# Adding the two expert results to each token: by VectorE after a load, or by accumulating transfers

### Which function is being tuned?

```
shared = silu(g) * u @ shared_down_w.T
shared = sigmoid(x @ shared_gate_w.T) * shared
probs = softmax(x @ gate_w.T)
top_w, top_i = top_k(probs, 2)            # two experts of eight, weights made to sum to 1
combine = zeros((T, E)).at[arange(T)[:, None], top_i].set(top_w)
ye = ...                                  # each expert's feed-forward result
out = einsum("teh,te->th", ye, combine) + shared
x = layernorm(x + out)
```

### What was edited?

The tile `yy`, its four loads and the eight additions of `picked_both` go. GpSimd issues four transfers that add what they bring to what lies at their destination. Each brings one pick of four tiles: for tiles 0 to 3 onto `acc` (shared result plus own row), for tiles 4 to 7 onto the token's own row in `x2x`. The second pick of a half waits until the first has landed. VectorE runs all steps of the shared expert first, then measures tiles 0 to 3, and then for each of tiles 4 to 7 adds the shared result and measures it.

```diff
@@ SyncE
-            for b in range(YB):
-                sp.wait_ge(s_sc[b], 16 * len(range(b, SLOT_TILES, YB)))
-            for i in range(TILES // 2):
-                load(yy[:, 2 * i:2 * i + 2],
-                     picked[4 * i * P:4 * (i + 1) * P].rearrange("(t p r) d -> p t r d", p=P, r=2), ld_y[i])
@@ GpSimd
             for i in range(SLOT_TILES):
                 from_slots(i)
+            for b in range(YB):
+                pool.wait_ge(s_sc[b], 16 * len(range(b, SLOT_TILES, YB)))
+            pool.wait_ge(s_fin3, TPC)
+            pool.wait_ge(s_xs, 16 * 2 * TILES)
+            for r in range(2):
+                for g in range(2):
+                    if r:
+                        pool.wait_ge(ld_y[g], 16)
+                    to = acc[:, 0:TPC] if g == 0 else x2x[:, TPC:, 0, 0:HID]
+                    rows = picked[8 * g * P:8 * (g + 1) * P].rearrange("(t p r) d -> p t r d", p=P, r=2)[:, :, r]
+                    nc.gpsimd.dma_start(to, rows, accum_op=ALU.add).then_inc(ld_y[2 * r + g], 16)
@@ VectorE
-            def picked_both(i):
-                ts = slice(2 * i, 2 * i + 2)
-                dve.wait_ge(ld_y[i], 16)
-                tt(acc[:, ts], yy[:, ts, 0], acc[:, ts] if i < 3 else x2x[:, ts, 0, 0:HID], ALU.add).then_inc(s_z3, 1)
-                dve.wait_ge(s_z3, 2 * i + 1)
-                tt(acc[:, ts], yy[:, ts, 1], acc[:, ts], ALU.add).then_inc(s_z3, 1)
-                dve.wait_ge(s_z3, 2 * i + 2)
...
-            for j in range(BEFORE, 2 * SFT + 1):
+            for j in range(BEFORE, NIT):
                 h(j)
+            dve.wait_ge(ld_y[2], 16)
+            for t in range(TPC):
+                stats(t)
+            dve.wait_ge(ld_y[3], 16)
             dve.wait_ge(s_dn, 2 * SFT)
-            for t in range(TPC, 6):
+            for t in range(TPC, TILES):
+                if t == 6:
+                    dve.wait_ge(s_dn, NIT)
                 gated(t)
-            h(2 * SFT + 1)
-            for i in range(4):
-                picked_both(i)
-                if i == 1:
-                    stats(0)
-                h(2 * SFT + 2 + i)
-            for t in range(1, 6):
-                stats(t)
-            dve.wait_ge(s_dn, NIT)
-            for t in range(6, TILES):
-                nc.vector.scalar_tensor_tensor(acc[:, t], ps_s[:, (t % TPC) * HID:(t % TPC + 1) * HID],
-                                               gate[:, t:t + 1], acc[:, t], ALU.mult, ALU.add).then_inc(s_fin3, 1)
                 dve.wait_ge(s_fin3, t + 1)
                 stats(t)
```

More of the change, by code:

```diff
@@ L263, in build @@
         acc = over("acc", [P, TILES, HID], "acc_lo")
-        yy = over("yy", [P, TILES, 2, HID], "wqup_lo")
         y_out = over("y_out", [P, TILES, HID], "wqup_lo", TILES * 2 * HID)
@@ L327, in build @@
         s_sc = [sem(f"s_sc{i}") for i in range(YB)]
-        s_fin3, s_z3, s_y3, s_ln3, s_rs3, s_yo, s_st = sem("s_fin3"), sem("s_z3"), sem("s_y3"), sem("s_ln3"), sem("s_rs3"), sem("s_yo"), sem("s_st")
+        s_fin3, s_y3, s_ln3, s_rs3, s_yo, s_st = sem("s_fin3"), sem("s_y3"), sem("s_ln3"), sem("s_rs3"), sem("s_yo"), sem("s_st")
         NIT = len(CHUNKS) * SFT
```

### What did one profiled run look like?

The page is one execution under the profiler, slowest core; times in us unless marked ns, Lnnn a source line. Parts: engine busy times, 40 slices in busy tenths (PEclk is TensorE's granted clock), DMA queues, the critical chain, the costliest instruction groups (busy, mean ns, idle before and its releaser), DMA issues.

```text
span 273.5 us, 6098 instructions
## 1 busy us (share of the span) xinstructions
PE 235.0 (86%) x1909; PEld 191.3 (70%) x1925; DVE 175.0 (64%) x408; ACT 165.1 (60%) x544; POOL 168.8 (62%) x187
## 2 busy tenths in 40 slices
PE   6999669797898878689965899999899999999950
PEld 2657456676677766578764687788699999998940
DVE  0357977849999797679688983687333333323781
ACT  2489875989788968688755433332355555552124
POOL 8384867787899697978966986570044444442044
PEclk9999999999999999999999999999999999999995
DMA  6980301208599976556059299323423433113704
GB/s 202 388 297 4 77 0 32 48 15 230 165 239 287 275 202 174 160 147 151 0 115 251 70 244 304 111 82 88 136 85 119 122 120 101 59 58 106 261 17 137
DMA packets 59438, 38.81 MB, mean 142 GB/s; under 512 B 35888, under 2 KB 55088, under 8 KB 59408
## 3 DMA queue, kind: packets, MB, share of 16 engines
q1 hardware_dynamic: 38928, 23.30, 29.8%
q10 hardware_dynamic: 18608, 9.89, 12.3%
q0 software_dynamic: 1872, 5.25, 5.4%
HBM read 18.05 MB, written 16.18 MB: 125 GB/s over the span
## 4 chain that ended last, share of the span: by engine, by line
PE 45%; DVE 18%; POOL 15%; ACT 12%; issue 6%; DMA 3%; ACTq 0%; SPq 0%; POOLq 0%; DVEq 0%
ACT junk L503 5%; PE ps_s L1031 5%; PE ps_p L1078 4%; PE ps_o L1078 3%; PE ps_q L1057 3%; PE ps_q L1058 3%; PE ps_q L1059 3%; PE ps_q L729 3%; ACT xT_sb L512 3%; DMA xT_sb<-xT_in 3%; PE ps_q L731 2%; PE ps_q L730 2%; DVE l_sb L1421 2%; POOL s_sb L1210 2%; POOL s_ex L1203 2%
## 5 line engine op out<-in xcount | busy, mean ns | idle before, releaser
L1261 POOL DMA_INDIRECT picked<-ye,xg x23 | 22.0, 958 | 42.8 <-ACT ye L668 42.5
L503 ACT ACTIVATE junk<-ps_q 128x128 f32<-128x128 f32 x128 | 33.8, 329 | 0.0
L503 ACT ACTIVATION_READ_ACCUMULATOR junk<-ps_q 128x1 f32 x128 | 31.9, 260 | 0.0
L1157 POOL TENSOR_TENSOR q_r<-q_r,nhalf 128x8 f32<-128x8 f32 x16 | 27.9, 1741 | 1.3
L1195 POOL TENSOR_TENSOR qs<-q_a,q_b 128x512 f32<-128x512 f32 x16 | 22.3, 1394 | 10.0 <-DVE q_b L1379 10.0
L492 ACT COPY qs<-ps_q 128x512 f32<-128x512 f32 x32 | 18.4, 593 | 12.5 <-PE ps_q L731 11.1
L1651 DVE TENSOR_TENSOR xg_lo<-ps_t,xg_hi 128x256 fp32r<-128x256 f32 x23 | 9.8, 424 | 24.4 <-ACT xg_hi L647 24.4
L1031 PE MATMUL ps_s<-sw_dn,s_sb 128*128 128x256 f32 (+1 forms) x96 | 24.3, 385 | 0.5 <-DVE s_sb L1640 0.3
L1210 POOL TENSOR_TENSOR s_sb<-s_ex,l_sb 128x512 f32<-128x512 f32 x16 | 18.4, 1149 | 9.4 <-DVE l_sb L1423 9.2
L1254 POOL DMA_INDIRECT slots<-x2x,row x16 | 17.5, 1096 | 9.4 <-DVE row L1518 5.5
L639 ACT ACTIVATE act_g<-ps_q 128x256 f32<-128x256 f32 (+3 forms) x18 | 8.2, 457 | 23.7 <-PE ps_q L731 23.7
(11 more groups left out here) (245 smaller groups left out, 719.4 us busy)
## 6 DMA issues: line engine op xcount, KB each, us to landing
slots<-pad ACTq DMA_DIRECT2D x8, 1024.0 KB, 4.9
vg<-vg_tok SPq DMA_DIRECT2D x32, 128.0 KB, 2.9
xg<-slots SPq DMA_DIRECT2D x23, 136.0 KB, 2.1
yy<-picked SPq DMA_DIRECT2D x4, 512.0 KB, 5.4
sw_raw<-wffn_in SPq DMA_DIRECT2D x6, 256.0 KB, 4.8
e_raw<-wffn_in SPq DMA_DIRECT2D x16, 88.0 KB
xT_sb<-xT_in SPq DMA_DIRECT2D x2, 512.0 KB, 5.7
w_raws<-w_qup_in SPq DMA_DIRECT2D x2, 512.0 KB, 8.2
```

Of the source, the lines that this page charges most:

```text
L503: nc.scalar.activation(junk[:, c % 2], ps_q[:, h * D:(h + 1) * D], ACT.Square, accum_out=q_ss[:, u % 2, h:h + 1]).then_inc(s_q_ss, 1)
L1157: return nc.gpsimd.tensor_tensor(dst, dst, nhalf[0:rows, 0:dst.shape[-1]], ALU.pow)
L1261: nc.gpsimd.indirect_dma_start(out=picked, out_offset=bass.IndirectOffsetOnAxis(ap=xg[:, i % XB, HID:HID + 1].bitcast(U32), axis=0), in_=y ...
```

### How fast was the old version?

| | before |
|---|---|
| median of 3 runs | 276.14 us (275.79 to 277.43) |
| profiled execution, its own time | 276.0 us |
| its span, first to last instruction | 273.5 us |
| mean granted TensorE clock | 0.986 |
| PE busy | 235.0 us (86%) |
| VectorE busy | 175.0 us (64%) |
| ScalarE busy | 165.1 us (60%) |
| GpSimd busy | 168.8 us (62%) |
| scatter of one slot tile (128 rows of 1 KB), on GpSimd | 958 ns, 23 times |
| `yy` from `picked`, four times | 512 KB each, 5.4 us from issue to landing |

### What did the forecast say?

The prediction took the last layer norm, not TensorE, to bound the end. Landing at 266.2 us plus 4.3 and 1.37 us put ScalarE at 271.9 instead of 269.75: +2.1 us, 278.3, raised to 279 us, range 274.3 to 287.

### What happened to the run time?

Run time went up by 1.7%.

| | before | after |
|---|---|---|
| first session, median | 276.32 us (275.79 to 277.43, 4 runs) | 280.9 us (279.52 to 282.19, 4 runs) |
| second session, median | 276.44 us (275.12 to 277.61, 19 runs) | 279.66 us (278.52 to 281.39, 4 runs) |
| ratio, first session | | 1.0172 (1.0129 to 1.0215) |
| ratio, second session | | 1.0125 (1.0054 to 1.0197) |
| profiled execution, its own time | 276.0 us | 280.79 us |

The medians come with the fastest and the slowest run. A ratio is estimated over the runs of its session and comes with its 95% interval, so it is not quite the quotient of the two medians. The change made the kernel slower by 1.2% in one session and 1.7% in the other; the two intervals together reach from 0.5% to 2.2%.

What follows compares the result with a forecast made beforehand.

Steps and rivals of the forecast that it cites:

- What bounds the end: At the kernel's end, the last layer norm sets the end, not TensorE; GpSimd works through four pairs of tiles.
- Where the transfers start: The four accumulating transfers start at 251.60 us, from where the plain loads are issued.
- The price of accumulation: On the 16 engines, each accumulating transfer reads its destination too: twice 5.8, 11.6 us of engine time.
- Preparation and waits: About 3 us for GpSimd's preparation and the waits, since the second pick waits until the first has landed.
- The landing: The last accumulating transfer lands near 251.6 + 14.6 = 266.2 us.
- What remains behind the landing: Four late tiles on VectorE, 1.08 us each, 4.3 us, then 1.37 us from GpSimd's last pair to ScalarE.
- The other side: If transfers land before 263.9 us, only tiles 6 and 7 are left after TensorE: about 274 us.

### Why was the prediction right, and where a step of it failed?

The prediction said 279 us, slower, with a range of 274.3 to 287 us. The kernel took 280.9 us in one session (before 276.32 us) and 279.66 us in another (before 276.44 us): slower by 1.7% (ratio 1.0172, 1.0129 to 1.0215) and by 1.2% (1.0125, 1.0054 to 1.0197).

**The main cause.** The four accumulating transfers keep the 16 DMA engines busy for 13.9 us, where plain loads of the same 2.10 MB took 5.8 us, so the last picks land 4.1 us after VectorE's last product of the shared expert instead of being added ahead of it. With the same four transfers overwriting instead of adding, the kernel took 277.31 us instead of 279.66 us on the same chip, their engine time fell to 6.2 us, and VectorE did not wait for them. That is 2.35 us of a loss of 3.2 us between the medians on that chip.

**A smaller second cause.** The change also moves VectorE's work: tile 0 is measured, and tiles 4 and 5 get their shared result, only behind the last product. This accounts for the rest. The kernel with overwriting transfers still took 0.87 us more than the kernel before on that chip. The kernel before with the new order alone, its plain loads kept, took 277.11 us against 276.3 us on another chip: 0.8 us, and by the interval of the ratio 0.5 to 1.8 us.

In the session before that one the loss was 4.6 us between the medians, of four runs each. Its 1.4 us more are not explained by these two parts. The ranges of the changed kernel in the two sessions overlap (279.52 to 282.19 us and 278.52 to 281.39 us).

Step by step:

- *What bounds the end.* The prediction took the last layer norm to set the end, not TensorE. Right: in all profiles the end follows GpSimd's last round, which starts 1.36 us before ScalarE's last start in the changed kernel, where the prediction used 1.37 us.
- *Where the transfers start.* The prediction let them start at 251.60 us, as the plain loads. That row shows only the last two of the four loads; the first was issued at 250.65 us, 2.55 us behind the start of the last scatter. In the changed kernel GpSimd's first issue came 253.94 - 250.86 = 3.08 us behind it, and the prediction had assumed 3.5 us.
- *The price of accumulation.* It was estimated as twice the engine time of the loads, 11.6 us, on the assumption that each transfer reads its destination too. Measured 13.9 and 13.5 us in two profiles, which is 2.3 to 2.4 times: this term was 1.9 to 2.3 us too small. With transfers made of 512 packets of 4 KB instead of 2,048 of 1 KB it was 12.1 us, against 6.2 us for the overwriting ones, whose packets had that size too although they read rows of 1 KB: a factor of 1.95. So a factor of about two remains with 4 KB packets, and the 1 KB pieces added 1.4 to 1.8 us. The runs show the factor, with mostly near 200 GB/s for adding and up to 460 GB/s for overwriting; that the second read makes it is only argued. The Trainium skill, Collectives: The Full Stack, "The bandwidth ceiling: the fold count and why AG ≠ RS ≠ AR", puts the half rate of a ring's reduce-scatter down to the two source reads of its addition and not to the cost of adding; this case's factor of 1.95 is of that size, and no run here separates the read from the addition.
- *Preparation and waits.* 3 us were added for GpSimd's preparation and for the second pick's wait for the first. From the first issue to VectorE's start on tile 4 it was 15.2 us in one profile and 16.1 us in the other. What is left of that beside the engines' busy time is 15.2 - 13.9 = 1.3 us and 16.1 - 13.5 = 2.6 us. The wait is not what cost: with the second picks sent to rows that nobody reads, so that they wait for nothing, the kernel took 279.32 us against 279.66 us, and VectorE went on just as late. The Trainium skill, DMA: Bandwidth & Descriptors, "Rules for kernel authors", says that an accumulate must wait for the semaphore of an earlier transfer to the same bytes; the runs here kept or avoided that wait and so don't test it.
- *The landing.* The sum of the last two terms was 14.6 us; measured were 15.2 and 16.1 us. That it came out so near is in part luck: too small an engine time and too large a term for preparation and waits offset each other. Counted from the start of the last scatter, the landing was forecast 18.1 us behind it and came 18.3 and 19.2 us behind it.
- *What remains behind the landing.* Four tiles at 1.08 us, 4.3 us, and 1.37 us on GpSimd. Measured: 269.14 to 273.54 us, 4.4 us, and 1.36 us. Right.
- *The other side.* It was said that with transfers that land before TensorE's last product ends, only tiles 6 and 7 would be left after TensorE, and about 274 us would be had. This step failed. The overwriting transfers landed 0.4 us ahead of VectorE's last product of the shared expert, on which TensorE's last one waits, and the kernel took 277.31 us. The diff has all four measurements of tiles 0 to 3, and addition and measurement of tiles 4 to 7, behind the last product, whatever the transfers do: from that product to the end 12.4 us, against 11.2 us in the kernel before. The price of this order, 0.8 us, was put at nothing in that branch.
- *The size of the first measurement.* In the profile of the first session 2.76 us more had arisen before the last scatter. Profiled again, the changed kernel's last scatter started at 248.73 us and that of the kernel before at 248.99 us, so most of it did not come back.

### What carries over to other kernels?

An accumulating transfer takes additions off VectorE but is paid for on the DMA engines, here with 12 to 14 us instead of 6 us for 2.1 MB. By this case, it can pay only where the engines have that time before anything waits for the data. VectorE had gaps between TensorE's steps in which the eight additions cost nothing: its last product started 14.2 us behind the last scatter with them and without them, so there was nothing to win. And when a change replaces a staged hand-over of pairs of tiles by one of halves, count separately what is left behind the last product in program order: here 0.8 us of the loss came from the order alone.

### What did the runs show of the hardware?

GpSimd needed 1.3 to 1.9 us to issue an accumulating transfer of 512 rows of 1 KB and 0.75 to 0.82 us for an overwriting one with the same access pattern. The four overwriting ones went out as 4 KB packets (576 packets in all) and the four accumulating ones as 1 KB packets (2,112); in both counts 64 are packets of under 512 bytes. Here is GpSimd's timeline of the overwriting version:

```profile
252.60 0.82 POOL L1315 DMA_DIRECT2D acc<-picked  x1 [2.10 <-issue]
253.43 0.79 POOL L1315 DMA_DIRECT2D x2x<-picked  x1
```

TensorE's granted clock fell in the middle of the kernel, in code that no edit touches. In the changed kernel's profile, by stretches (us, busy time and instructions of PE, PE's weight loads, VectorE, ScalarE and GpSimd, granted clock, DMA share, GB/s):

```profile
116.00:118.00 2.00, 0.00 (x0) 0.00 (x0) 1.93 (x5) 0.98 (x2) 2.00 (x2) 1.00 1.02 335
118.00:120.00 2.00, 1.87 (x9) 1.87 (x10) 1.93 (x5) 0.59 (x1) 1.83 (x3) 0.54 0.71 176
120.00:122.00 2.00, 2.00 (x23) 1.60 (x22) 1.64 (x3) 1.60 (x7) 1.64 (x3) 0.60 0.03 8
```

The engine had been idle from 116 to 118 us, and then ran for some 4 us mostly at the lower of its levels, 1.2 instead of 2.4 GHz. The idle time alone does not tell the two kernels apart: at this place it was as long in the kernel before, where the clock stayed at 1.00. The first matrix products behind it, in the kernel before and then in the changed one, with the idle time in brackets:

```profile
116.77 0.66 PE L864 MATMUL ps_p<-tab_sb,s_sb 128*128 128x128 f32 x4 [2.28 <-POOL s_sb L1210]
```

```profile
118.13 1.11 PE L858 MATMUL ps_p<-tab_sb,s_sb 128*128 128x128 f32 x4 [2.27 <-POOL s_sb L1204]
```

Eight transposes at this place took 1.91 us there, and 1.04 us in each of the three profiles with SyncE's loads, in the old order or the new. All five profiles with GpSimd's new transfers had such a dip (the eight took 1.12 to 1.91 us). In the timed executions the mean clocks were 0.974 to 0.980 for the changed kernel in both sessions, 0.977 to 0.989 with overwriting transfers and 0.973 to 0.991 for the kernel before. These means do not measure the dip alone: they also count the end, where TensorE has nothing left to do and the level is 0.50, from 269 us on in the changed kernel's profile and to its last instruction at 278.9 us. The dip can cost time: in the first profile of the changed kernel the product behind the transposes and their successors started 2.95 us later than in the kernel before (122.03 against 119.08 us), and the transposes 1.78 us later (119.04 against 117.26 us), so 1.2 us arose in it. But the medians leave little for it: the overwriting version, whose profile has it, lost 0.87 us to the kernel before, and the kernel before in the new order, whose profile does not have it, lost 0.8 us. Whether the changed program favours the dip stays open.
